# Unread TensorE products in two waits and a different order around the softmax shift of a vision block

### What is the reference?

```python
h = tok(x, W, b)                                   # 16 images x 784 tokens x 64
h = h + memory(layernorm(h))                       # gradients of all images, AdamW step, then recall:
#   retrieved = lmm(new_Ws, new_bs, queries);  lmm: x = x + silu(x @ W + b), twice
# attention of h' = layernorm(h)
q, k, v = rope(rms(h') @ wq.T), rope(rms(h') @ wk.T), rms(h') @ wv.T
scores = einsum("bhtd,bhsd->bhts", q, k) / 4
att = softmax(where(causal, scores, -1e30))
y = einsum("bhts,bhsd->bhtd", att, v)
# output projection, residual, router (top 2 of 8), experts
```

### What does the change do?

It sets five things. Before the recall, TensorE multiplies the identity with 320 columns of constants into a bank that is overwritten later. In `prepare` of the first image it multiplies four times 448 columns of expert weights into the bank of the first image's rotated queries and keys, after these were read; nobody reads the products. The first two scores products wait for one maximum less (head pair 0, banks 0 and 1) and for all of them (head pair 1, banks 2 and 3). VectorE's four shift rows of the first image are handed out one at a time, between maxima of the second image. And the turn string puts the first part of the shift two blocks of maxima sooner.

```diff
--- before.py
+++ after.py
@@ -1025,8 +1025,14 @@
                     ins = mm(P[r, bank, 0:piece_width(q)], weights(r), moving[r, piece_cols(q)], start=True, stop=True)
                 return ins
 
+            def unread(bank, weights, moving):
+
+
+                mm(P[:, bank, 0:moving.shape[1]], weights, moving, start=True, stop=True)
+
             def recall():
 
+                unread(LAYER2_BANK[0], ident, con[:, C_ID:C_ID + 320])
                 pe.wait_ge(S["nws_ready"], 1)
                 pe.wait_ge(S["later_loaded"], 16 * len(LATER_LOADS))
                 for q in range(4):
@@ -1095,6 +1101,8 @@
                 yield
                 if not i:
                     yield
+                    for k in range(4):
+                        unread(qk_bank(0, 0) + 1, wmh[:, 0:128], wmh[:, 0:448])
                 yield
 
                 for o in range(3):
@@ -1202,7 +1210,7 @@
                     if m >= 2:
                         pe.wait_ge(S["exp_done"], m - 1)
                     else:
-                        pe.wait_ge(S["smax_read"], READ[1])
+                        pe.wait_ge(S["smax_read"], READ[1] - 1 + hp)
                     for j in range(2):
                         first_q = min(q0, q1 - LEAST)
                         last = mm(P[0:TP, (m % 2) * 2 + j, 0:q1 - first_q], kx[i][:, hp, kb * TP:(kb + 1) * TP],
@@ -2007,6 +2015,8 @@
                     V.tensor_scalar(qx[i][64:96, h, tok_cols(1)], P[64:96, SHIFT_BANK + 1, 0:width(1)],
                                     con[64:96, C_MAXROW + h:C_MAXROW + h + 1], None,
                                     ALU.mult).then_inc(S["mrow_dve"], 1)
+                    if not i:
+                        yield
                 yield
             rank = con[0:TP, C_RANK:C_RANK + NT * NE].rearrange("p (t e) -> p t e", e=NE)
 
@@ -2169,8 +2179,8 @@
 OWN_COL = GROUP_AT[OWN_GROUP]
 RAW_PARTS = 4
 
-ATTENTION_TURN = ("omm" + "ppppqppq" + "xxxxq" * 4 + "xxd" + "x" * 10 + "u" + "x" * 9 +
-                  "sysyu" + "syysysy" * 7 + "t" + "syysysy" + "sysysy" + "sysysys" + "zyzt" +
+ATTENTION_TURN = ("omm" + "ppppqppq" + "xxxxq" * 4 + "xxd" + "x" * 8 + "u" + "x" * 11 +
+                  "sysyu" + "syyusysuy" + "syyusysy" + "syysysy" * 5 + "t" + "syysysy" + "sysysy" + "sysysys" + "zyzt" +
                   "zzzbc" + "zzzza" * 2 + "zza" + "zzzzr" * 2 + "g" + "zzr" * 5 + "hw")
 POOL_ROUTE = 4
 EXPERT_TURN = "eea" * 3 + "er" * 12 + "ev"
```

### What does the profiler show before the change?

How to read it: one execution, slowest core, us unless ns; L and a number is a source line. 1 busy time by engine, 2 the same in 40 slices (tenths; PEclk the granted TensorE clock), 3 DMA queues, 4 the chain that set the end, 5 groups by cost and what they waited for, 6 DMA issues and landing times. The chain is left out here.

```text
span 285.8 us, 8984 instructions; the slowest of 8 cores (282.2 to 285.8 us)
## 1 busy us (share of the span) xinstructions
PE 256.3 (90%) x3738; PEld 161.9 (57%) x3738; DVE 199.9 (70%) x460; ACT 179.1 (63%) x339; POOL 68.1 (24%) x103
## 2 busy tenths in 40 slices
PE   2799887999999998788996999998979789999996
PEld 1355434666666676437964555545537466586663
DVE  2378878999989984848897487655467587466652
ACT  1888987888989962596676346666766343344430
POOL 7204513222000000420260220234031447120311
PEclk9999999999999999996598599999999999999999
DMA  6851891000000000000000000000002310331000
GB/s 160 217 162 28 183 260 51 5 5 5 5 5 5 3 5 6 0 2 0 0 2 2 0 0 2 1 1 2 0 2 50 126 52 2 108 106 46 1 17 12
DMA packets 8552, 11.72 MB, mean 41 GB/s; under 512 B 3552, under 2 KB 6272, under 8 KB 8512
## 3 DMA queue, kind: packets, MB, share of 16 engines
q1 hardware_dynamic: 8512, 11.16, 14.4%
HBM read 10.70 MB, written 0.45 MB: 39 GB/s over the span
## 5 line engine op out<-in xcount | busy, mean ns | idle before, releaser
L1682 ACT ACTIVATE su<-P 128x448 f32<-128x448 f32 (+3 forms) x48 | 23.7, 497 | 38.2 <-PE P L1301 35.3
L1623 ACT ACTIVATE pt<-P 112x672 f32<-112x672 f32 (+3 forms) x44 | 27.3, 644 | 17.1 <-PE P L1208 16.7
L1301 PE MATMUL P<-xm,wmh 128*128 128x448 f32 (+3 forms) x96 | 35.1, 369 | 1.7 <-DVE hh L2140 1.4
L1301 PE MATMUL P<-xm,wml 128*128 128x448 f32 (+3 forms) x96 | 32.5, 341 | 0.0
L2140 DVE TENSOR_TENSOR hh<-su,P 128x448 f32<-128x448 f32 (+3 forms) x48 | 26.3, 560 | 8.2 <-ACT su L1682 7.2
L637 POOL TENSOR_TENSOR x_rows<-x_rows,alr_rows 128x512 f32<-128x512 f32 (+1 forms) x13 | 15.7, 1223 | 47.4 <-DVE error L1843 28.7
L1208 PE MATMUL P<-qx,kx 128*112 128x336 f32 (+2 forms) x88 | 22.8, 355 | 3.1 <-ACT pt L1623 1.9
L1166 PE MATMUL P<-kx,qx 128*112 128x336 f32 (+4 forms) x72 | 24.2, 388 | 1.6 <-DVE mx L1986 1.2
L873 PEld LDWEIGHTS P<-dz_rows,x_rows 64*64 64x64 f32 x392 | 19.2, 134 | 9.2 <-issue 9.1
L1369 ACT ACTIVATE dz_rows<-P 128x512 f32<-128x512 f32 (+1 forms) x26 | 15.0, 576 | 13.8 <-PE P L857 13.8
L1301 PEld LDWEIGHTS P<-xm,wmh 128*128 128x128 f32 (+1 forms) x96 | 17.4, 182 | 10.7 <-issue 4.9
(11 more groups left out here) (247 smaller groups left out, 630.7 us busy)
## 6 DMA issues: line engine op xcount, KB each, us to landing
x1f<-in_patches SPq DMA_DIRECT2D x4, 512.0 KB, 4.9
pt<-wts_rows SPq DMA_DIRECT2D x16, 112.0 KB, 3.1
mraw<-in_w SPq DMA_DIRECT2D x8, 181.0 KB, 4.3
pt<-wts_rows SPq DMA_DIRECT2D x16, 84.0 KB, 2.6
x1f<-in_patches SPq DMA_DIRECT2D x3, 256.0 KB, 4.4
rope<-in_rope SPq DMA_DIRECT2D x2, 294.0 KB, 5.7
con<-in_con SPq DMA_DIRECT2D x1, 416.0 KB, 6.7
w<-in_w SPq DMA_DIRECT2D x1, 384.0 KB, 7.4
```

Of the source, the lines that this page charges most:

```text
L1301: last = mm(P[0:m, b + n % 2, 0:width(c)], w[:, o:o + m], xm[j][:, tok_cols(c)], start=(w is wmh), stop=(w is wml))
L1623: nc.scalar.activation(pt[0:TP, (11 * i + n) % 2, 2 * hp:2 * hp + 2, q0:q1], P[0:TP, b:b + 2, unread:unread + q1 - q0], ACT.Exp, scale=flo ...
L1682: nc.scalar.activation(su[0:r, n % 2, 0:w], P[0:r, 2 + n % 2, 0:w], ACT.Silu).then_inc(S["silu_done"], 1)
```

### How fast was the old version?

| | before |
|---|---|
| median of 3 runs | 287.96 us |
| profiled execution's own time | 287.52 us |
| its span, slowest core (core 6) | 285.8 us |
| spans of the 8 cores | 282.2 to 285.8 us |
| mean granted TensorE clock, cores 0 and 6 | 0.976, 0.963 |
| busy: TensorE, VectorE, ScalarE, GpSimd | 90%, 70%, 63%, 24% |

### What was predicted before the run?

TensorE, which the others queue behind, twice at half clock, was taken as the bound between 113 and 165 us. Products 1.2, order 2.0 and second fall 0.8 us total 4.0: 287.96 less 4.0 is 284.0 us, range 280.8 to 287.4 us.

### What happened to the run time?

Run time went down by 1.4%.

| | before | changed |
|---|---|---|
| median | 289.42 us (4 runs) | 283.94 us (283.49 to 284.76, 4 runs) |
| ratio to before | | 0.9862, 95% interval 0.9822 to 0.9902 |
| profiled execution's own time | 287.52 us | 283.65 us |
| its span, slowest core | 285.8 us (core 6) | 281.7 us (core 5) |
| spans of the cores | 282.2 to 285.8 us | 279.7 to 281.7 us |

The kernel became 1.4% faster, 4.0 us by the ratio; the prediction said 1.4%, 284.0 us. The two medians above differ by more, as the four runs of before reach from 287.14 to 291.75 us; the ratio compares like with like, and 24 and 19 later runs of the kernel before had medians of 287.85 and 288.0 us.

A forecast was written before the change was run, and what follows sets the result against it.

The forecast's parts named there:

- The order: Maxima, shift rows and first scores: reordering returns 0.4 us, 0.6 us and 1.0 us, sum 2.0 us, on the path.
- ScalarE's queue: VectorE waited 0.47 us for ScalarE's sizes behind the shift rows; turning the maxima two blocks sooner returns about 0.4 us.
- one maximum less: First scores waited 1.00 us for the last maximum; asking one maximum less returns about 0.6 us.
- the rows: VectorE's four shift rows took 2.01 us in one piece while TensorE waited; one at a time returns about 1.0 us.
- The product ahead of the recall: Unread product before the recall: sits in a wait and is worth nothing by itself.
- The four products in the preparation: First image's preparation: fill a 0.93 us wait at near 0 cost; 2.0 us back if clock holds, at 60%: 1.2 us.
- The second fall of the clock: Around the scores, some 10 us long, worth 3 to 4 us; shorter wait may prevent it, 20 to 25%: 0.8 us.
- The way to a slower kernel: Filling products delay the spreads, TensorE idles more behind ScalarE, clock falls later, over the scores; ends at 289 us.

### Why the total was right, and two of its terms were not

The main cause of the gain is the order around the scores: the earlier first scores and VectorE's rows one at a time. With the order alone the kernel took 0.9936 of the time before (0.9891 to 0.998), 1.8 us less, and the average core's span (over the eight cores of all executions) went from 283.75 to 281.98 us. With the unread products alone it took 0.9997 (0.9955 to 1.0039), and the average core gained 0.2 us. Either half of the order taken out of the changed kernel loses most of the 1.4%: 0.9973 with the rows in one piece, 0.9963 with the first scores and the shift as late as before. On top of the order the products do bring something: the changed kernel's average core is at 280.97 us, 1.0 us below the order alone.

That the predicted total of 4.0 us came out is luck in good part. A term put at nothing was worth about as much as a term of 1.2 us lacked, and the average core gained 2.8 us, not 4.0.

- **The order, said to be worth 2.0 us: right.** Its parts were 0.4 us for ScalarE's queue and 0.6 us for one maximum less, together 1.0 us, and 1.0 us for the rows. In the traces the first fold to the first scores product went from 4.07 to 3.16 us, 0.9 us; how much of it is ScalarE's queue and how much the maximum was not measured apart. From the first maxima product to the first scores product it was 0.6 us with the order alone (18.0 to 17.4 us), and 1.1 us in the changed kernel against the one with late scores (18.2 and 19.3 us). From the first scores product to the weighted values of the fifth piece, cores at full clock took 14.2 to 14.3 us before and 13.3 us after, 1.0 us. Both passed through to the end, as the later stretches lasted the same. With the rows written in one piece, a maxima product of TensorE waited 1.38 us for VectorE, which had its 2.01 us of rows to write first.

- **The product ahead of the recall, said to be worth nothing: wrong by 0.8 to 1.1 us on most cores.** The step that failed was to read one core's clock for all. On core 6, which the prediction read, the clock did not fall there; on six of eight it did, to half, for 3.4 us, and their stretch from the updated weights to the attention's input took 8.3 us instead of 7.2 us. With the product none of 40 profiled cores fell, without it 16 of 24. It costs nothing, as it runs while TensorE waits for VectorE's weight update (0.81 us in a wait of 0.91 us). Taken out of the changed kernel it cost the average core 0.3 us in all, less than its stage says and within the noise of that comparison.

- **The four products in the preparation, said to hold the clock at 60% and to return 1.2 us: the term was mis-sized.** They fit the wait and cost nothing, as predicted: from the value projection to the first spread it took 2.39 us before and 2.40 us after. But they did not hold the clock. They put its fall off, from 1.1 us behind the first spread to 4.6 us in the changed kernel, and to 5.5 us over all 40 profiled cores with them (medians), over the second image's value projection and the maxima. On 20 of the 24 cores without them the fall was 10.2 us long, on 37 of the 40 with them 6.8 us and on the other three 3.4 us. It ended no sooner: 11.4 us behind the first spread without them, 11.9 us with them. The part of it that went away had cost little over the spreads (3.53 against 3.39 us), as TensorE at full clock only waits there for the others (0.55 us for VectorE behind the last spread), and 1.03 us at the second image's value projection (2.75 against 1.72 us). The part that stayed lies where TensorE is busy 5.00 of 5.00 us at a granted clock of 0.65 or 0.66, and it reached further into the maxima: 6.8 us behind the first maxima product instead of 5.1 us. So the first maxima came 1.2 us sooner, and from there to the shift it took 1.19 us longer (11.54 to 12.73 us with the products alone). In their stage they brought 0 to 0.3 us. Leaving them out of the changed kernel cost the average core 0.6 us, and the slowest core 1.2 us by the ratios (0.9905 against 0.9862, intervals that overlap), so the size at the end is less sure than that in the stage.

- **The second fall of the clock, counted with 0.8 us: about right in size, and by chance.** Six of eight cores fell there before, one of them (core 6, the slowest) for 10.2 us, and three of eight after, for 3.4 us each. A fall of 3.4 us cost these cores 0.7 to 1.5 us, that of 10.2 us 2.9 us (17.2 instead of 14.3 us). How often it comes is not settled by one execution of each kernel: with the products alone no core fell there, without the recall's product seven of eight did. Each half of the order, taken out of the changed kernel, brought 1.3 to 1.6 us more of half clock to the average core, and the time rose by about three times what the wait itself is worth (0.9973 and 0.9963 against 0.9862, 3 us, for waits of 1.0 and 0.9 us).

- **The way to a slower kernel** (the fall comes later, over the scores, and lands at 289 us) was half right: the clock did fall later, but over the maxima, where it only took back what the products had won.

Time at half clock was a poor measure of time lost. The products alone took 3.7 us of it away from the average core (14.9 to 11.2 us) for 0.2 us of its span; the order took away 0.6 us (to 14.3 us) and brought 1.8 us. Part of the first gap may be the later start that is told below, and not the clock.

The Trainium skill, "TensorE: Matmul & The Clock Gate", section "What's actually happening", says that the throttled clock is the default and activity lifts it, and that the chip's activity check runs freely, not started by the kernel. The traces are in keeping with the second statement: the same program fell at the recall on some cores and not on others, in the same execution. Every clock record of the 64 profiled cores is at 0.50 or 1.00, the two levels.

Open: the parts do not add up. Order alone 1.8 us and products alone 0.1 us make 1.9 us, together they made 4.0 us. The average core shows less of this (1.8 and 0.2 us against 2.8 us). Two things on record bear on it.

- **A fall that nobody counted.** On 6 of the 64 profiled cores the clock fell for 3.4 us at 221 to 224 us, in the experts, and these cores took 72.7 to 72.9 us from the experts' first product to the end, nearly all others 71.3 us (two took 72.2 and 72.5 us without such a fall). In four of the eight profiled executions one of them was the slowest core: with the products alone, without the four products, with the rows in one piece and with the late scores. The changed kernel's profiled execution had none. The slowest core stood 1.9 to 2.1 us above the average core before, 1.3 us in the changed kernel and 1.5 us without the recall's product (four executions each), and 2.1 to 2.4 us in the other five. So the changed kernel's 1.4% may be flattered by few executions; that is argued, not shown.
- **A later start.** The updated weights, up to which nothing differs but a product that TensorE runs in a wait, were there at 116.4 us before (mean of the eight cores of one execution), at 117.3 us in the changed kernel, and at 117.1 to 117.9 us in the six others. From there to the end the average core took 167.1 us before, 163.3 us changed, 164.2 us with the order alone and 165.1 us with the products alone, so 3.8, 2.9 and 2.0 us less; of the last, 1.0 us is that no core fell at the scores in that execution. Whether the later start is chance or comes with the changed programs is not settled, as there is one profiled execution of each.

### What carries over to other kernels?

Before paying for work that only keeps TensorE's clock up, look at what sets the pace in the stretch that ran slow: half clock over work that another engine paces costs little, and a fall that is only put off may land where TensorE is the limit. Read the clock of every core, not of the slowest one, since one core's trace showed neither the recall's fall nor the one in the experts, nor how common the one at the scores was. And where two engines hand small pieces to each other, split the long job of one (four rows, 2.01 us) and wait only for the banks that are used: this returned nearly 2 us by itself.

### What was not expected of the hardware?

The clock fell with TensorE at work most of the time. In the kernel before, all eight cores fell 0.2 to 1.9 us behind a wait of 0.93 us, which follows the value projection (14 products of 32 columns in 1.47 us). No idle time in the 6 us ahead of the fall was longer than 1.1 us, and TensorE was busy in 4.57 of 6.00 us on core 6. One product of 320 columns of constants in a wait of the recall (0.81 us, two matmuls in the trace) was enough to keep it up there on 40 of 40 cores; in the preparation four products of 448 columns (1.09 us) put the fall off by some 3.5 to 4.4 us and did not prevent it. Why the one held and the other did not is not shown.
